# Five early stores ahead of five reloads in the output part of an attention block with a residual

**Trace summary.** How to read it: one execution, slowest core, us unless ns; L and a number is a source line. 1 busy time by engine, 2 the same in 40 slices (tenths; PEclk the granted TensorE clock), 3 DMA queues, 4 the chain that set the end, 5 groups by cost and what they waited for, 6 DMA issues and landing times.

```text
span 1034.5 us, 11733 instructions; the slowest of 8 cores (1028.7 to 1034.5 us)
## 1 busy us (share of the span) xinstructions
PE 852.7 (82%) x3874; PEld 517.5 (50%) x3874; DVE 749.5 (72%) x827; ACT 787.3 (76%) x1058; POOL 652.0 (63%) x647
## 2 busy tenths in 40 slices
PE   0055889998999889998899989898989999999980
PEld 0023456555555555555555555555555656655540
DVE  2254778796878787888688878887877856587670
ACT  3365787998899798979798979897969744468870
POOL 5477777777777768687778777777776610333420
PEclk9996687888898799889888889888978999999995
DMA  9999999999999999999999999999999444489998
GB/s 281 335 340 337 338 334 340 342 336 336 341 340 345 341 340 342 339 335 344 341 342 344 342 341 340 331 343 341 341 345 332 151 132 194 163 288 321 353 351 312
DMA packets 25596, 329.43 MB, mean 318 GB/s; under 512 B 2624, under 2 KB 3648, under 8 KB 6080
## 3 DMA queue, kind: packets, MB, share of 16 engines
q1 hardware_dynamic: 25536, 328.69, 93.4%
HBM read 295.12 MB, written 33.55 MB: 318 GB/s over the span
## 4 chain that ended last, share of the span: by engine, by line
DMA 36%; PE 21%; DVE 17%; POOL 9%; issue 7%; ACT 4%; SPq 2%; POOLq 1%; DVEq 1%; ACTq 0%
DMA slots<-item 36%; DVE slots L631 9%; POOL slots L367 8%; PE ps L1270 6%; PE ps L929 4%; ACT slots L483 2%; PE ps L1231 2%; PE ps L1033 2%; SPq L288 2%; DVE neg_max L685 2%; DVE slots L898 1%; ACT slots L511 1%; PE ps L1009 1%; PE ps L982 1%; PE ps L997 1%
## 5 line engine op out<-in xcount | busy, mean ns | idle before, releaser
L483 ACT ACTIVATE slots<-slots 128x4096 uint8<-128x4096 f32 x128 | 476.2, 3730 | 63.1 <-DMA slots<-item 63.0
L367 POOL TENSOR_TENSOR slots<-slots 128x2048 f32<-128x2048 f32 x95 | 430.7, 4538 | 92.4 <-DMA slots<-item 80.3
L631 DVE TENSOR_REDUCE slots<-slots 128x256 f32<-128x2048 f32 (+1 forms) x128 | 361.5, 2827 | 38.9 <-POOL slots L367 38.9
L929 PE MATMUL ps<-slots 128*128 128x512 f32 x512 | 266.5, 657 | 2.9 <-POOL slots L409 2.9
L945 PE MATMUL ps<-slots 128*128 128x256 f32 x512 | 145.3, 421 | 5.5 <-POOL slots L409 5.5
L929 PEld LDWEIGHTS ps<-slots 128*128 128x128 f32 x512 | 98.8, 208 | 94.2 <-issue 93.5
L511 ACT ACTIVATE slots<-ps,neg_max 128x256 f32<-128x256 f32 x256 | 118.6, 488 | 22.9 <-DVE neg_max L685 11.7
L945 PEld LDWEIGHTS ps<-slots 128*128 128x128 f32 x512 | 102.1, 209 | 49.4 <-issue 32.9
L685 DVE TENSOR_REDUCE neg_max<-ps 128x4 f32<-128x1024 f32 x64 | 78.0, 1219 | 48.0 <-PE ps L982 47.7
L898 DVE TENSOR_TENSOR slots<-slots,ps 128x1024 f32<-128x1024 f32 x64 | 77.1, 1219 | 22.6 <-ACT ps L607 20.3
L982 PE MATMUL ps<-slots 32*128 32x256 f32 x512 | 78.2, 426 | 18.4 <-ACT slots L502 9.9
(11 more groups left out here) (100 smaller groups left out, 938.3 us busy)
## 6 DMA issues: line engine op xcount, KB each, us to landing
slots<-item SPq DMA_DIRECT2D x138, 2048.0 KB, 25.2
out<-slots SPq DMA_DIRECT2D x14, 2048.0 KB, 27.4
out<-slots SPq DMA_DIRECT2D x8, 512.0 KB, 15.7
slots<-w_qkv_t SPq DMA_DIRECT2D x1, 3072.0 KB, 33.5
wp_t<-w_proj_t SPq DMA_DIRECT2D x1, 1024.0 KB, 18.4
wp_n<-w_proj SPq DMA_DIRECT2D x1, 1024.0 KB, 20.8
con<-tables SPq DMA_DIRECT2D x1, 460.0 KB, 3.2
```

The source lines that it names most:

```text
L367: pool.tensor_tensor(paired_rows[m % 2].rearrange("p (a r w) -> p a r w", r=2, w=W), rows[:, :, 0:2, :], rows[:, :, 2:4, :], ALU.add)\
L483: act.activation(junk[:, n % 2, :], slots[:, s, :], ACT.Square, bias=slots[:, s, 0:1], scale=-1.0, accum_out=sumsq[:, b % 2, t:t + 1]).the ...
L631: dve.tensor_reduce(dst, src, AX.XY, ALU.add).then_inc(pooled_done, 1)
L929: last = pe.matmul(bank(lc), lhsT=pooled[:, t, lc * P:(lc + 1) * P], rhs=w_t[:, t, 0:2 * TD], start=(t == 0), stop=(t == TILES - 1), skip_ ...
```

**Old kernel.**

| what | before |
|---|---|
| time, median of 3 (lowest to highest) | 1038.1 us (1035.2 to 1040.39) |
| the profiled execution: its own time, span of its slowest core | 1036.31 us, 1034.5 us |
| spans of the 8 cores | 1028.7 to 1034.5 us |
| busy over the span: PE, DVE, ACT, POOL | 82%, 72%, 76%, 63% |
| bytes moved, mean rate | 329.43 MB, 318 GB/s |
| 2 MB loads in the whole program: median from issue to landing | 138, 25.2 us |
| 2 MB stores, median from issue to landing | 14, 27.4 us |

**Task.**

```python
def _L0_conv_ref(x, w_qkv, temperature, w_proj, bn_gamma, bn_beta):
    xr = x.reshape(b, c, PH, fh, PW, fw).mean(axis=(3, 5))       # 64x64 pooled to 16x16
    qkv = jnp.einsum('bchw,oc->bohw', xr, w_qkv)
    q, k, v = jnp.split(qkv, 3, axis=1)                          # 8 heads of 32
    q = _l2norm(q)
    k = _l2norm(k)
    attn = jax.nn.softmax(jnp.einsum('bhld,bhmd->bhlm', q, k) * temperature, axis=-1)
    out = jnp.einsum('bhlm,bhmd->bhld', attn, v)
    out = jax.image.resize(out, (b, TD, h, w), method='bilinear')
    out = jnp.einsum('bchw,oc->bohw', out, w_proj)
    mean = out.mean(axis=(0, 2, 3), keepdims=True)
    var = out.var(axis=(0, 2, 3), keepdims=True)
    return (out - mean) * jax.lax.rsqrt(var + EPS_BN) * gamma + beta

x = x + _L0_conv_ref(_gn(x), ...)                                # _gn: group norm, 32 groups
```

**Modification.** The table says after which store SyncE issues which reloads: before, reload 11 after store 0, reloads 12 and 13 after store 2, and 14 and 15 after store 4. Now all five come after store 4. Each reload still waits for its slot's store to land. Tile sizes, the work of the other engines and all bytes stay the same.

```diff
-RELOADS_AFTER = {0: (0,), 2: (1, 2), 4: (3, 4)}
+RELOADS_AFTER = {4: (0, 1, 2, 3, 4)}
```

**After the run.** The kernel now needs 0.75% more time.

| | before | after |
|---|---|---|
| time, median of 10 runs (lowest to highest) | 1037.45 us (1034.98 to 1040.39) | 1045.26 us (1042.33 to 1055.36) |
| ratio after / before, 95% interval | | 1.0075 (1.0052 to 1.0098) |
| profiled execution: its own time, span of its slowest core | 1036.31 us, 1034.5 us | 1044.1 us, 1042.3 us |
| spans of the 8 cores | 1028.7 to 1034.5 us | 1033.8 to 1042.3 us |
| 2 MB stores, median from issue to landing | 27.4 us | 36.9 us |

The changed kernel is slower by 0.75%, 7.8 us.

What follows compares the result with a forecast made beforehand. The prediction took the DMA engines to bound the output part from about 920 us. Idle DMA time of 11.3 us against 4.5 before adds 6.8 us to the original's time, giving 1044.8 us, range 1040 to 1050.

Steps and rivals of the forecast that it cites:

- the end is bound by DMA: Output part from about 920 us: DMA share stays near 1, stores drain at 354 GB/s, compute is off the end's path.
- idle time grows by 6.8 us and all lands that much later: Before store 4, 901 to 934.1 us: 11.3 us of DMA time idle against 4.5 before, delaying everything by 6.8 us.
- nothing is lost or won after store 4: After 934 us: reloads 11 to 14 go out together behind store 4, the queue stays full, no further change in time.
- Stores 5 and 6: After store 4: these two stores were to issue late, but behind a full queue; no size given.
- counter-case: Five reads in a row, then stores alone, at 350 GB/s: some 4 us come back, about 1041 us; within 0.5% given 0.28.
- the rival: After store 4: the loss comes from the block of five reads and late stores 5 and 6; no chance given.
- nothing would starve: After store 4: 24 us of transfers cover reload 15's wait; tile 11, wanted near 975 us, has its load long before.
- slower by over 0.5%: Whole kernel: the changed kernel's time rises by more than 0.5%, chance 0.68.

**Why the prediction was right, and where its terms were off.**

**The main cause of the measured slowdown.** The output part ends when the DMA engines have moved its bytes, not when the computing ends. Holding all five reloads back until store 4 leaves the DMA engines with single stores and holes between them: from 10 to 42 us after the first store, the share falls from 0.82 to 0.53 and the rate from 281 to 211 GB/s, means over 8 cores. Those bytes are added to the backlog at the end. Two runs show this from both sides. With only the first reload put back behind store 0, and the other four still in a block, the output part took 143.6 us (142.4 to 144.9) on cores at full clock, where the changed kernel beside it took 150.0 us (148.7 to 151.3); the ratios of the whole times, 1.0005 and 1.0043, say the same more weakly, as their intervals overlap. With 4.2 MB of extra writes put into the holes, the changed kernel's output part took 149.3 us on another chip, no longer than its 150.6 us without them.

**That the end is bound by DMA.** Right. The adds of the tiles kept their pace of 6.9 us, the last stores went out from 1002.70 us before and from 1001.98 us after, and the final wait for landings grew from 22.3 to 30.9 us.

**That idle time grows by 6.8 us and all lands that much later.** Right in its mechanism and near in size, in part by luck: 1044.8 us was forecast and 1045.26 us measured, a rise of 7.8 us over the original's 1037.45 (ratio 1.0075, interval 1.0052 to 1.0098). Counted in bytes, the early stretch moved (281 - 211) GB/s x 32 us = 2.2 MB less, 6.4 us at 350 GB/s. Counted in busy share it would be (0.82 - 0.53) x 32 = 9.3 us, too much. The two counts differ because the sparse transfers run faster: 211 / 0.53 = 398 GB/s of busy time in the changed kernel against 281 / 0.82 = 343 GB/s in the original. The prediction priced all busy time at 354 GB/s. It gave the changed kernel 21.8 us of such work in the 33.1 us before store 4, which is 233 GB/s, and the original 33.1 - 4.5 = 28.6 us, which is 306 GB/s; 211 and 281 were measured. Both are over 20 GB/s too high, and only because the two errors are nearly alike is the difference right, 73 GB/s forecast and 70 measured. Idle time by itself was off too: it put the changed kernel's at 11.3 us in 33 us, where the share says about 0.47 x 32 = 15 us.

The Trainium skill, HBM Reference, section Specifications (TRN2), says that the two cores of a pair share their memory's bandwidth, about 358 GB/s each when both stream, while one streaming alone measures about 425 GB/s. This case's traces agree with the first figure (351 to 354 GB/s in the final drain on the cores shown). They go towards the second where stores are sparse (365 and 367 GB/s over 5 us at shares of 0.93 and 0.92), but also in one full stretch (392 GB/s from 970 to 980 us); no run here stopped one core of a pair to show that the sharing is the reason.

**That nothing is lost or won after store 4.** This step is off by a small term. Over the 68 us that follow, the rate fell from 341 to 331 GB/s, 0.7 MB or 1.9 us at 350. With the 6.4 us that makes 8.3 us, against the 8.8 us by which the output part grew (150.6 - 141.8). Stores 5 and 6, which the prediction expected late, went out earlier than in the original: store 5 at 943.1 us, 3 us after its tile was added, where the original issued it at 956.3 us, behind the two reloads that waited for stores 3 and 4. The prediction also named as its counter-case that five reads in a row would run at 350 GB/s and return 4 us, a figure it did not work out; the one slice it names, 5 us at 262 GB/s, is worth 1.3 us. They did not run at 350: from 940 to 960 us the changed kernel's slowest core moved 270, 298, 308 and 308 GB/s at shares of 0.97 to 0.99:

```profile
940.00:945.00 5.00, 4.85 (x28) 2.90 (x28) 3.01 (x4) 3.87 (x6) 1.91 (x3) 1.00 0.97 270
945.00:950.00 5.00, 4.83 (x28) 2.82 (x28) 4.33 (x4) 4.00 (x5) 0.95 (x2) 1.00 0.98 298
950.00:955.00 5.00, 4.86 (x26) 2.51 (x25) 3.39 (x3) 4.46 (x4) 2.54 (x3) 1.00 0.99 308
955.00:960.00 5.00, 4.95 (x27) 2.63 (x27) 3.13 (x4) 3.80 (x6) 2.70 (x3) 1.00 0.99 308
```

The slowest core of the original moved 321 GB/s in those 20 us:

```profile
940.00:960.00 20.00, 19.59 (x107) 10.72 (x105) 13.95 (x12) 16.25 (x18) 7.65 (x9) 1.00 1.01 321
```

but over 8 cores the mean is 306 GB/s in the original and 305 in the changed kernel. Such a rate stands in both kernels where reads and stores are in flight together; it is not a mark of the new order.

So the rival, that the order behind store 4 costs time of its own, holds for a small part at most, and even that is not shown. On the chip where they ran side by side, the changed kernel had 334 GB/s over those 68 us and the kernel with the first reload put back 336 on its full-clock cores, a difference worth 0.4 us. What made up the 1.9 us is open; no run isolated it.

**That nothing would starve.** Right: the five reloads landed 17.7 to 34.7 us after their issue at 933.6 to 942.7 us, and VectorE's adds waited only for ScalarE, at most 1.9 us at a time, never for a load.

**The range and the chances.** 1040 to 1050 us held 1045.26 us, and slower by over 0.5% was the case given 0.68.

**What to carry to other kernels.**

When a part of a kernel ends in a backlog of DMA, the useful question about a new order is which bytes can be moved while the producers are still slow; a transfer held back there is paid at the end at the full transfer rate, even if nobody waits for its data. One early transfer of the right size can fill most of the hole: here the first of the five reloads alone took 6.4 us off the output part. Count such a hole in bytes moved, not in busy share, since the share of sparse and of crowded transfers does not stand for the same bytes: with that one reload early the stretch moved 276 GB/s at a share of 0.70, the original 281 GB/s at 0.82.

**What the runs showed of the hardware that was not expected.**

A fully busy DMA share is not one rate. On the slowest core of the kernel before, the 20 us from 940 us, in which reloads and stores mix, moved 321 GB/s at share 1.01, the 20 us after that 356 GB/s at share 1.00, and the stores alone at the end 354 GB/s. Single slices of 5 us scatter more than that (400 GB/s at share 1.12, then 211 at 0.93, from 940 us); a share above 1 shows that the slices are too short to be taken one by one.

A lower granted TensorE clock in the output part cost the DMA-bound part too: with one early reload, cores at 0.81 took 146.2 to 146.9 us in the two runs of that kernel, cores at 0.98 or more 141.2 to 144.9 us. Their tiles, and so their stores, came later: the last tile's first store went out 114.5 to 114.8 us after the first store, against 110.3 to 111.7 us.
